# Value projections of two cross-attention stages: six 512-column jobs per batch in place of twelve of 256, and a new spread of the projections

**Profile.** The page is one execution under the profiler, slowest core; times in us unless marked ns, Lnnn a source line. Parts: engine busy times, 40 slices in busy tenths (PEclk is TensorE's granted clock), DMA queues, the critical chain, the costliest instruction groups (busy, mean ns, idle before and its releaser), DMA issues.

```text
span 1906.2 us, 44656 instructions
## 1 busy us (share of the span) xinstructions
PE 1640.4 (86%) x12684; PEld 1223.0 (64%) x12684; DVE 1023.2 (54%) x3558; ACT 894.7 (47%) x2785; POOL 652.4 (34%) x940
## 2 busy tenths in 40 slices
PE   3999999999999894778888888999999996868886
PEld 2677777777777583555656556676666664746664
DVE  1444455555555413776666445555555654457775
ACT  1444444444444321435666454555555562236664
POOL 0222222222222202554444244445454552024443
PEclk8999989999999996879999999999999998989997
DMA  7910003000000201000000143334333431000000
GB/s 179 187 34 0 0 9 125 9 8 8 8 8 0 92 17 58 1 9 15 21 21 17 53 126 100 94 104 120 103 103 92 132 104 48 0 18 19 18 12 20
DMA packets 72656, 99.78 MB, mean 52 GB/s; under 512 B 10265, under 2 KB 69503, under 8 KB 72063
## 3 DMA queue, kind: packets, MB, share of 16 engines
q1 hardware_dynamic: 72574, 98.78, 19.0%
HBM read 63.20 MB, written 35.56 MB: 52 GB/s over the span
## 4 chain that ended last, share of the span: by engine, by line
PE 30%; issue 10%; DVE 6%; DMA 5%; ACT 5%; POOL 3%; SPq 1%; DVEq 1%; ACTq 0%; POOLq 0%
PE ps_job L1661 8%; PE ps_four L1661 7%; DMA skew_xl<-bd_stage 3%; PE ps_out L1814 2%; DMA ctx_in<-in_ctx 2%; PE ps_turned L1896 2%; ACT v L1006 2%; PE ps_turned L1915 2%; PE ps_four L1778 2%; PE ps_four L1888 2%; PE ps_out L1661 1%; PE ps_turned L1794 1%; PE ps_out L1929 1%; ACT w L940 1%; POOL bd_stage L818 1%
## 5 line engine op out<-in xcount | busy, mean ns | idle before, releaser
L853 POOL TENSOR_SCALAR probs<-probs,rr 112x375 f32<-112x375 f32 (+1 forms) x384 | 201.6, 525 | 646.9 <-DVE rr L1492 646.9
L1105 ACT ACTIVATE probs<-biased,mx 112x375 f32<-112x375 f32 (+1 forms) x384 | 205.6, 535 | 401.2 <-DVE mx L1487 381.7
L1178 DVE COPY probs_T<-ps_turned 125x336 f32<-125x336 f32 (+1 forms) x384 | 162.3, 423 | 143.8 <-PE ps_turned L1896 141.2
L885 POOL TENSOR_SCALAR v<-v,rr 112x375 f32<-112x375 f32 x256 | 148.6, 599 | 233.2 <-DVE rr L1350 233.2
L1487 DVE CUSTOM_DVE_ANT_0 biased<-ps_four,w 112x375 f32<-112x375 f32 x256 | 138.6, 541 | 145.0 <-PE ps_four L1888 143.3
L818 POOL TENSOR_TENSOR bd_stage<-bd_stage,content_mask 112x486 f32<-112x486 f32 x128 | 168.3, 1333 | 101.1 <-DVE bd_stage L1281 101.1
L1006 ACT ACTIVATE v<-w,mx 112x375 f32<-112x375 f32 x256 | 154.0, 606 | 99.9 <-DVE mx L1339 99.5
L1896 PE MATMUL ps_turned<-ident,probs 112*125 112x112 f32 (+1 forms) x896 | 173.1, 287 | 19.6 <-ACT att_T L940 18.5
L1896 PEld LDWEIGHTS ps_turned<-ident,probs 112*125 112x125 f32 (+1 forms) x896 | 124.0, 182 | 62.7 <-issue 27.4
L1888 PE MATMUL ps_four<-kT,qz 64*112 64x375 f32 (+1 forms) x768 | 145.8, 457 | 12.9 <-DVE mx L1487 12.9
L1915 PE MATMUL ps_turned<-probs_T,v 125*64 125x112 f32 (+1 forms) x1792 | 130.0, 272 | 0.0
(11 more groups left out here) (235 smaller groups left out, 3819.2 us busy)
## 6 DMA issues: line engine op xcount, KB each, us to landing
skew_xl<-bd_stage SPq DMA_DIRECT2D x128, 212.6 KB, 2.8
w<-skew_xl SPq DMA_DIRECT2D x128, 164.1 KB, 2.7
ctx_in<-in_ctx SPq DMA_DIRECT2D x32, 375.0 KB
skew_ca<-ff_out SPq DMA_DIRECT2D x1, 3402.0 KB, 37.4
w<-skew_ca SPq DMA_DIRECT2D x1, 2625.0 KB, 25.1
region_b<-in_L_xattn_sa_wkv SPq DMA_DIRECT2D x1, 2048.0 KB, 9.9
region_a<-in_L_xattn_ca_wkv SPq DMA_DIRECT2D x1, 2048.0 KB, 29.1
region_b<-in_L_xattn_ff_w SPq DMA_DIRECT2D x2, 1024.0 KB, 6.2
```

The costliest lines, as they stand in the source:

```text
L853: nc.gpsimd.tensor_scalar(pb[0:S, k, 0:s.NK], pb[0:S, k, 0:s.NK], rr[0:S, k:k + 1], 1.0, ALU.mult, ALU.mult).then_inc(sems["normed"], 1)
L885: nc.gpsimd.tensor_scalar(pb8[0:S, k, :], pb8[0:S, k, :], rr8[0:S, k:k + 1], 1.0, ALU.mult, ALU.mult).then_inc(sems["normed"], 1)
L1105: nc.scalar.activation(pb[0:S, k, 0:s.NK], tb[0:S, i % 2, 0:s.NK], ACT.Exp, bias=mx[0:S, k:k + 1], scale=-1.0, accum_out=rs[0:S, k:k + 1]) ...
L1178: return nc.vector.tensor_copy(out, in_)
```

**Timings so far.**

| what | before |
|---|---|
| median time, three runs | 1900.75 us |
| the profiled execution's time | 1908.75 us |
| its span | 1906.2 us |
| TensorE matmul (PE) busy | 1640.4 us, 86% |
| VectorE (DVE) busy | 1023.2 us, 54% |
| ScalarE (ACT) busy | 894.7 us, 47% |
| GpSimd (POOL) busy | 652.4 us, 34% |
| ca, 260 to 500 us: PE busy | 116.0 of 120 us, then 114.6 of 120 us |
| xl, 1100 to 1570 us: PE busy | 179.5 of 200 us, then 253.6 of 270 us |

**Reference program.**

```python
# ca (first block)
q = layer_norm(x) @ wq                       # 112 x 1024
k, v = jnp.split(layer_norm(context) @ wkv, 2, axis=-1)   # 375 x 1024 each
sim = (einsum('bhnd,bhmd->bhnm', q, k) + rel_pos_bias(rel_emb, n, m)) * SCALE
out = einsum('bhnm,bhmd->bhnd', softmax(sim), v) @ wo + bo
# xl (third block): the same shapes, with segment and relative-position terms in the scores
v = einsum('bch,hnd->bcnd', context, Wv)
scores = (ac + rel_shift(bd) + ef) / sqrt(64) - NEG * content_mask
attn_out = einsum('bqnd,hnd->bqh', einsum('bnqc,bcnd->bqnd', softmax(scores), v), Wo)
```

**Modification.** A value job of a split stage now computes 512 columns (eight heads) for one block of 125 keys instead of 256 (four heads): a batch has six such jobs, three per half of the heads. A half may be written when the last of its eight heads has been used, which is slot 13 for the first half and slot 21 for the second; before, the four groups could be written from slots 9, 13, 17 and 21. The cost of a V job in the schedule goes from 6 to 11, and the budget of a slot now counts only the jobs that may start before the last slot, over the slots before the last. That budget rule holds for every 64-wide stage.

```diff
-        cost = dict(Q=4, K=9, V=6, E=1, BD=7, QKV=12)
+        cost = dict(Q=4, K=9, V=11, E=1, BD=7, QKV=12)
...
-                if t % 2:
+                if t % 4 == 3:
 
                     for c in range(NC):
-                        todo["V", t // 2 * NC + c] = (read + LAG_V, need - self.HT + LAG_V)
+                        todo["V", t // 4 * NC + c] = (read + LAG_V, need - 3 * self.HT + LAG_V)
...
-            budget = sum(cost[k] for k, _ in todo) / (end + 1 - slot)
+            budget = sum(cost[k] for k, t in todo if todo[k, t][0] < end) / max(end - slot, 1)
...
-            return [("V", t // 2 * NC + c) for c in range(NC)]
+            return [("V", t // 4 * NC + c) for c in range(NC)]
...
-                        last = copy(v64v[0:CW, t % NC, t // NC * 2 * P:(t // NC + 1) * 2 * P], ps[0:CW, 0:2 * P])
+                        last = copy(v64v[0:CW, t % NC, t // NC * 4 * P:(t // NC + 1) * 4 * P], ps[0:CW, 0:4 * P])
...
-                        cols = slice(t // NC * 2 * P, (t // NC + 1) * 2 * P)
-                        last = product_split(ps[0:CW, 0:2 * P], [(cT[:, k, keys], ctx_lo[s.name][:, k, keys], hi[s.name][1][k][:, cols],
+                        cols = slice(t // NC * 4 * P, (t // NC + 1) * 4 * P)
+                        last = product_split(ps[0:CW, 0:4 * P], [(cT[:, k, keys], ctx_lo[s.name][:, k, keys], hi[s.name][1][k][:, cols],
                                                                   wv[:, k, cols]) for k in range(KD)])
```

**After the run.** Slower: a run takes 2.6% more time than it did.

The change made the kernel slower: 1953.03 us (1947.26 to 1958.46) against 1900.83 us, a ratio of 1.0259 with a 95% interval of 1.0211 to 1.0308. The profiled execution took 1948.98 us, 40 us more than that of before; the medians are 52 us apart, since the profiled execution of before (1908.75 us) was longer than the median of its kernel and that of after shorter.

The account below looks back on a forecast made before the run. TensorE was taken to bound both changed stages, ca and xl. Of 10 to 17 us saved, ca's gain counted whole and xl's half, about 11 us off 1900.83 us: 1890 us, range 1876 to 1905.

Parts of the forecast that it names:

- TensorE bounds the stages, so its time comes off the end: In ca and xl: TensorE is the limit (ca's waits for its longest kind total 6.1 us), so time removed there shortens the kernel.
- The sum: Value jobs of ca and xl: 0.1 to 0.18 us saved per pair, 10 to 17 us over sixteen batches.
- priced 256 more columns at 0.107 us: Value-job matmuls: 120 more columns cost 0.05 us, so 256 more about 0.107 us, a 512-column job 1.46 us.
- the new spread to cost nothing in ca: In ca: softmax work runs three slots behind, so the last three value jobs clumped in slot 21 cost nothing.
- 0.6 to 1.1 us of gain per batch: Value jobs of one ca or xl batch: six pairs, each saving 0.1 to 0.18 us.
- What moves is the placement of the value jobs: First three value jobs from slot 13 instead of 9, last three in slot 21; xl's early slots lose filler, halving its gain.
- The way to slower that was named: In every second xl batch, one more wait and a dozen slower matmuls: 3.9 us, some 15 in all; slower chance 0.14.
- the 1.6 us wait that it took as its model: In xl: a 1.59 us wait for ScalarE, followed by 376-column matmuls of 0.52 us in place of 0.33.

**Why the prediction was wrong.**

The prediction was 1890 us, 11 us faster; the kernel took 1953 us. Two of its steps failed: it followed only the value jobs through the new placement, and it counted 10 to 17 us of saved TensorE time that is not there.

- **The main cause.** The new spread moved the position products of heads 8 and 9 of xl one slot earlier (a slot is one head's turn in a batch), into a moment when the staging buffer of head 9 is still being emptied. ScalarE copies each head's position product from PSUM, where TensorE writes it, into such a buffer, and a DMA stores it from there to memory. Four buffers go round; the buffer of head 9 is that of head 5, and the store of head 5 takes about 7 us because the 375 KB load of the next batch's context is issued 0.48 us ahead of it. It took 7.2 us before the change too, but then head 9 needed the buffer a slot later, and ScalarE waited 2.53 us in the batch looked at. After the change it waited 5.72 us, its attention copy stood behind that, TensorE stood still for 3.8 us and then ran for 6.2 us at a granted clock of 0.50 (1.2 GHz). That makes 6.9 us (half of the 6.2 us counted as lost, an estimate) against the 6.6 us by which an xl batch grew (61.6 to 68.2); xl as a whole grew by 36 of the 41 us between the two profiles. With the context load moved behind the store of head 9, and nothing else touched, the batch took 61.3 us and the kernel 1910.06 us, 1.0013 (0.9989 to 1.0036) of the time before. With only the two products a slot later it took 1923.35 us.

- **"TensorE bounds the stages, so its time comes off the end."** In ca TensorE did wait for little, before and after. For xl the step rests on averages. TensorE there is fed through ScalarE, and ScalarE works through its copies in order: one copy held back by a DMA holds back all behind it. With the attention copy put ahead of the held one, the kernel took 1929.98 us although ScalarE still waited (4.52 us in the batch looked at, against 5.72).

- **The sum: 0.1 to 0.18 us saved per pair of jobs, 10 to 17 us in all.** The prediction priced 256 more columns at 0.107 us, which came from the difference of two start-to-start times rounded to 0.01 us (0.12 and 0.17 us). In the profile after, a 512-column matmul holds TensorE for 0.233 us, twice the 0.118 us of a narrow one in a long run: 256 more columns cost 0.115 us, so nothing is saved per column. Only the gap where a job opens is left to save, and narrow jobs standing back to back had none between them. ca, where TensorE waits for little, shows no gain: 47.5 us per batch before and 47.9 after. The difference is about the 0.44 us of a new wait for the attention copy, in a slot that the new spread leaves without jobs; the prediction expected the new spread to cost nothing in ca. The predicted 0.6 to 1.1 us of gain per batch is not there.

- **A second source for the price of a matmul.** The Trainium skill, page "TensorE: Matmul & The Clock Gate", section "Wait — 56ns, not 53.3ns?", gives a matmul a fixed cost of about 2.5 ns beside its columns. An estimate by this page of the Trainium skill: 36 matmuls fewer per batch save 36 x 2.5 ns = 0.09 us. The trace agrees that the fixed part is small (0.118 against 0.233 us). The 215.7 ns that the same section of the Trainium skill gives for 512 columns is less than the 0.233 us measured here, and the measured time is what the sums above use.

- **"What moves is the placement of the value jobs."** This is the step that failed at the greatest cost. The diff also changes the cost of a V job and the rule for a slot's budget, and with them many other jobs of xl moved, every position product from head 8 on among them. The prediction followed only the value jobs and asked what fills TensorE when they leave; it did not ask where the position products go and what they need there (a free staging buffer). The profile before had the sign: in xl TensorE waited 10.8 us for copies into these buffers, up to 2.9 us at a time. With the old 256-column jobs in the new slots the kernel took 1972.63 us, so the placement alone brings a loss of this size and more.

- **The way to slower that was named: thinner early slots, more waits for the query copy, 1910 us.** The waits for the query copy went from 14.8 to 17.7 us in xl, so that was not it. That it named the right form, one more wait per batch with the lower clock after it, was partly luck: the 1.6 us wait that it took as its model is a wait for the query copy, but in ScalarE's order this copy stood right behind one that waited 2.53 us for the staging buffer. The prediction took it for the length of the chain of query, copy and segment product. The place, the size (3.8 against 1.6 us) and the number (every batch of the loop, not every second) were wrong. With wide jobs and all other jobs of xl in their old slots, those waits came to 20.6 us and the kernel to 1921.63 us; why 14 us of loss remain there stays open.

What stays open: the stage behind xl, xff, up to the first result of rms, took 129.9 us in the profile before and 138.8 after, with a granted clock of 0.91 and 0.83, in code that nobody touched. So about 9 of the 41 us lie outside the cause told above. The kernel with the context load behind head 9 has 138.3 us there as well; its profile ends level because xl as a whole took 521.2 us in it against 526.1 before. The kernel with 256-column jobs in the new slots has 135.7 us there, so the stretch is long without the wide jobs too. There is one profile of the kernel before, and what sets the clock there was not tried.

**What to carry to other kernels.**

When a change alters a cost or a budget of a schedule, write out the whole schedule before and after and follow every job that moved to the buffer that it needs, not only the jobs that the change is about. A buffer that goes round through a DMA is free when that DMA has landed, and a large load issued just ahead of it can decide when. Here moving the load (1910.06 us) did more than moving the work (1923.35 us), but the load has a due time too: behind the last store of the batch it came too late, TensorE waited for it seven times, 7.3 us each, and the kernel took 1974.94 us. Take the price of a wider operation from a long run of the narrow one (its start-to-start time over many), never from the difference of two rounded ones.

**What the runs showed of the hardware.**

- A 212.6 KB store issued 0.48 us behind a 375 KB load on the same queue was the slowest of its stretch, 6.9 us to landing, against 2.3 to 2.9 us for the stores of a like stretch with no load ahead of them. With that load moved behind the store of head 9, the slowest of all 128 stores took 4.3 us in place of 7.5. The Trainium skill, page "DMA: Bandwidth & Descriptors", section "Queues, rings and completion order", says that each DMA engine takes the descriptors of one issuing engine's ring in ring order. The late store fits that (6.9 us), but the traces do not show when the load landed, and whether the store stood behind it or shared the engines with it, the runs do not tell apart.
- TensorE's cost per column is the same for matmuls of 256 and of 512 columns here, 0.46 ns (0.233 us over 512, 0.118 us over 256), at a granted clock of 1.00.
- A stand of 3.8 us was followed by 6.2 us at a granted clock of 0.50, so by an estimate (half of the 6.2 us) the lower clock cost another 3.1 us on top of the wait.
- ScalarE's copies run in the order of its program: while one waited 5.72 us for a DMA, the attention copy behind it came late and TensorE stood for 3.80 us; with the attention copy ahead of it TensorE stood for the held product for 1.7 to 2.6 us.
